# Normalisation in fourteen steps between the scores, decode ahead of a chunk's low part, and a constant block set by ScalarE

## The chip, the cores and the metric

The kernel runs on one core of a Trainium2 chip. The metric is the device time of the whole program in microseconds (us), as the median of several runs. The engines are TensorE (PE; its weight loads are PEld), VectorE (DVE), ScalarE (ACT), GpSimd (POOL) and SyncE (SP), which here only issues DMAs. Each works its own instructions in order, and they meet at semaphores. SBUF is the on-chip memory, a PSUM bank takes the result of matmuls.

## The reference, cut to what matters

The input x is (4, 1024, 256), four batches of 1024 tokens.

```python
xn = (x - mean(x)) / sqrt(var(x) + 1e-5)              # over the 256 features, eps in the root
q, k, v = split(xn @ w_attn + b_attn)                 # 16 heads of 16
a = softmax(causal(q @ k.T / 4)) @ v
attn = a @ w_proj + b_proj
Wg, Wu, Wd = dequant_nvfp4(packed, scales)            # 4-bit codes, one scale for 32 values
gate, up = xn @ Wg.T, xn @ Wu.T                       # 2048 wide
gelu = tanh(0.79788 * (gate + 0.044715 * gate**3)) * gate * 0.5 + gate * 0.5
out = x + attn + (gelu * up) @ Wd.T
```

Everything is float32 in the reference. The kernel keeps that precision by splitting operands into a high and a low part and adding three products.

## The kernel before

**One list orders everything.** `program_steps` (L89) writes one list of steps by hand. Every engine walks the same list and issues its own instructions of each step, so two steps that stand in some order in the list stand in that order on every engine that takes part in both. There is no planner with costs.

**Unpacking (first part).** Twelve chunks of packed weights (order in `UNPACK`, L51) are decoded. A step `codes` has SyncE load the packed chunk k+3 (after VectorE has read chunk k), VectorE turn codes into 8-bit floats with five operations (L650 to L661; for the first three also the scales, L665), and GpSimd multiply them by the scales (L530) into `WF`, two buffers. A step `unpack` has TensorE transpose the chunk in two halves (L841), ScalarE copy the high part (L574) and VectorE subtract it to get the low part (L672). In the old order `unpack(k)` stands ahead of `codes(k+2)`. GpSimd's product of chunk k+2 also waits for the transposes of chunk k, as they read the same buffer.

**The FFN runs beside all of it.** `ffn_pieces` (L72) cuts it into pieces, six for each pair of 128-column tiles and each unit of 256 tokens, 128 pairs in all: TensorE's gate and up products (L822), then ScalarE's copy, square and tanh (L615 to L625), VectorE's two products (L781, L787), GpSimd's product with up (L556), ScalarE's high part (L631), GpSimd's low part (L561), and TensorE's down product (L972), which waits for both parts. `PIECES_UNPACK`, `PIECES_QKV` and `PIECES_AT` say how many pieces have been issued at each point of the list; 64 are by the end of the part before the scores, and 53 fall to a group such as G=5 (a little over 1.6 groups have 88), 48 to G=7.

**Normalisation.** A batch has four units of 256 tokens. A step `ln_stats` is one block on VectorE: two statistics (L684), two aggregates (L687), twelve operations on two numbers a partition for the inverse root (`inverse_root`, L230 to L238), each of which waits for the one before through a semaphore, and two that apply it (L691). A step `ln_turn` transposes the unit on TensorE (L856) and splits it (L585, L696); for later batches SyncE also stores it (L439) to be fetched by ScalarE's queue. Batch 0 is normalised at the start: unit 0 before unpacking, units 1 to 3 after it, mixed with the q/k and v products. The next batch is normalised inside the second group of the current one, G=1, 5 and 9.

**Between unpacking and the scores** the list has 60 entries. The attention weights are split (`split_attn`, L579 and L677, five pieces as one block); `fold_bias` (in unpacking, at chunk 6) spreads the v bias into rows (L723) and multiplies it with w_proj (L893). Four q/k parts are made: product (L867), bias (L705), three splits into bf16 (`qk_first`, `qk_rest`, `qk_second`, `qk_third`: L597, L710, L601, L536) and a spill to DRAM (L448). The splits of a part share one buffer, so `qk_first` of the next waits until the spill has landed. `stage` (L459) loads q and k of a group back, and the first scores wait for it.

**Attention groups.** G = 0 to 15 are four heads of one batch each. A group's list has 96 entries (half-slots): 48 weight products (L918) with exponentials (L609), masks on GpSimd (L550), value products (L933), and the 48 score products of the next group (L885) through two PSUM banks, whose maxima VectorE takes (L734, L736) before the bank is free. `at(e)` is entry 2e. For unit u the load stands at entry 2 + 22u, the statistics at 8 + 22u and the turn at 20 + 22u.

**Constants.** At the start VectorE fills 32 partitions of `KS` (8192 columns) with ones (L644), one of five fills for which TensorE waits before its first instruction. ScalarE's queue first issues the three loads of the scales.

## Time and profile before

| what | us |
| --- | --- |
| median of 3 runs | 1337.15 (1336.78 to 1346.41) |
| the profiled execution | 1338.82, its span 1337.1 |
| busy: TensorE, VectorE, ScalarE, GpSimd | 1174.1, 872.0, 737.4, 504.5 |

The span is the time from the first to the last instruction of the profiled execution; 1.7 us lie around it. Busy times can't be added up, as the engines work side by side. In the rows below a line number such as L736 is that of the kernel before. A stretch `a:b` counts from the start of the span. PEclk is TensorE's granted clock as a share of 2.4 GHz.

### The profile page before, as it was taken

Reading aid. Unit: us, or ns where it says so; the run is one execution under the profiler, and the core shown is the slowest. Engines: PE = TensorE matmul, PEld = TensorE weight load, DVE = VectorE, ACT = ScalarE, POOL = GpSimd, SP = SyncE. Lnnn points to the kernel's source line nnn. Section 1 sums busy time; section 2 is a strip of 40 time slices with the busy share of each in tenths; the row PEclk is TensorE's granted clock in tenths of the full one; section 3 lists DMA queues with packets and bytes.
Section 4 is the critical chain, followed back from the end, with each engine's and each line's share of the span. In section 5 each row is a group of like instructions: output and inputs, shape, how many; then the busy total and the mean of one; then the engine's idle time right before and its main releaser. Section 6 shows DMA issues by size and latency. Waiting matters only on the chain.

```text
span 1337.1 us, 22863 instructions
## 1 busy us (share of the span) xinstructions
PE 1174.1 (88%) x8372; PEld 862.0 (64%) x8372; DVE 872.0 (65%) x2290; ACT 737.4 (55%) x1518; POOL 504.5 (38%) x469
## 2 busy tenths in 40 slices
PE   3357688987999999988999999988999999999997
PEld 3357576655677776765777776666666666666666
DVE  8546587758585757657585757657585767586623
ACT  2233334754566655655566655555666655566673
POOL 3442343432344333442344333442344233423342
PEclk9687889988999999988899999988999999999999
DMA  6100330231322103331322104331323023302011
GB/s 136 48 1 25 110 80 25 73 84 58 119 80 81 33 22 118 107 96 48 114 85 66 47 5 125 118 88 56 106 94 96 16 81 111 104 17 57 17 33 48
DMA packets 76463, 94.48 MB, mean 71 GB/s; under 512 B 12992, under 2 KB 63552, under 8 KB 76352
## 3 DMA queue, kind: packets, MB, share of 16 engines
q1 hardware_dynamic: 65616, 86.53, 21.5%
q10 hardware_dynamic: 10736, 6.49, 1.7%
q8 instruction: 67, 1.10, 0.3%
q14 instruction: 44, 0.36, 0.1%
HBM read 48.57 MB, written 44.04 MB: 69 GB/s over the span
## 4 chain that ended last, share of the span: by engine, by line
PE 60%; DVE 17%; DMA 6%; issue 3%; POOL 3%; ACT 2%; SPq 1%; POOLq 0%; ACTq 0%; DVEq 0%
PE bank L822 19%; PE bank L885 9%; PE bank L933 9%; PE bank L972 9%; PE bank L918 7%; PE bank L867 3%; DVE MX L734 3%; DVE bank L736 3%; DMA QS<-qk_parts 3%; PE bank L908 2%; DMA QF<-in_L_attn_encodings 2%; DVE A L787 1%; DVE A L781 1%; PE bank L877 1%; POOL A L556 1%
## 5 line engine op out<-in xcount | busy, mean ns | idle before, releaser
L609 ACT ACTIVATE PR<-bank 128x512 f32<-128x512 f32 (+3 forms) x768 | 368.8, 492 | 372.9 <-PE bank L918 370.5
L556 POOL TENSOR_TENSOR A<-A,U 128x512 f32<-128x512 f32 x128 | 165.0, 1289 | 409.1 <-DVE A L787 409.1
L736 DVE CUSTOM_DVE_ANT_0 bank<-bank,causal 128x128 f32<-128x128 f32 (+3 forms) x512 | 249.0, 494 | 106.9 <-PE bank L885 103.8
L885 PE MATMUL bank<-KS,QS 96*128 96x512 bf16 (+3 forms) x768 | 240.7, 338 | 61.3 <-DVE MX L736 28.1
L972 PE MATMUL bank<-WD,HI 128*128 128x256 f32 x1024 | 257.2, 317 | 31.8 <-POOL LO L561 31.7
L918 PE MATMUL bank<-QS,KS 99*128 99x512 bf16 (+3 forms) x768 | 256.7, 341 | 6.5 <-DMA QS<-MT 3.4
L822 PE MATMUL bank<-xT,WG 128*128 128x256 f32 x1536 | 257.3, 308 | 1.5 <-ACT A L617 1.5
L822 PE MATMUL bank<-xT,WU 128*128 128x256 f32 x1536 | 249.2, 301 | 1.4 <-DVE WU L672 1.3
L822 PEld LDWEIGHTS bank<-xT,WG 128*128 128x128 f32 x1536 | 216.8, 198 | 25.3 <-issue 14.0
L734 DVE TENSOR_REDUCE MX<-bank 128x1 f32<-128x512 f32 x256 | 175.9, 687 | 77.0 <-PE bank L885 75.2
L822 PEld LDWEIGHTS bank<-xT,WU 128*128 128x128 f32 x1536 | 208.2, 191 | 21.0 <-issue 9.8
L972 PEld LDWEIGHTS bank<-WD,HI 128*128 128x128 f32 x1024 | 182.5, 197 | 53.0 <-issue 44.8
L885 PEld LDWEIGHTS bank<-KS,QS 96*128 96x128 bf16 x768 | 72.8, 99 | 200.9 <-DVE MX L736 89.1
L561 POOL TENSOR_TENSOR LO<-A,HI 128x512 fp32r<-128x512 f32 x128 | 164.0, 1281 | 90.6 <-ACT HI L631 90.6
L933 PE MATMUL bank<-PR,V 128*17 128x512 f32 (+3 forms) x1536 | 165.0, 502 | 0.8 <-POOL PR L550 0.8
L550 POOL TENSOR_SCALAR_AFFINE_SELECT PR<-PR 128x512 f32<-128x512 f32 x128 | 91.3, 713 | 185.5 <-ACT PR L609 185.1
L972 PE MATMUL bank<-WD,LO 128*128 128x256 f32 x512 | 147.5, 288 | 0.0
L781 DVE SCALAR_TENSOR_TENSOR A<-A,G 128x512 f32<-128x512 f32 x128 | 95.7, 748 | 74.2 <-ACT A L617 74.0
L631 ACT ACTIVATE HI<-A 128x512 fp32r<-128x512 f32 x128 | 80.3, 628 | 99.7 <-POOL A L556 90.0
L787 DVE SCALAR_TENSOR_TENSOR A<-A,G 128x512 f32<-128x512 f32 x128 | 91.7, 716 | 29.4 <-ACT A L625 29.4
L972 PEld LDWEIGHTS bank<-WD,LO 128*128 128x128 f32 x512 | 101.2, 198 | 2.2
L918 PEld LDWEIGHTS bank<-QS,KS 99*128 99x128 bf16 x768 | 74.1, 99 | 44.1 <-ACT PR L609 12.1
(87 smaller groups left out, 1147.0 us busy)
## 6 DMA issues: line engine op xcount, KB each, us to landing
qk_parts<-PX SPq DMA_DIRECT2D x32, 384.0 KB, 2.6
KS<-qk_parts SPq DMA_DIRECT2D x32, 384.0 KB, 5.8
QS<-qk_parts SPq DMA_DIRECT2D x32, 384.0 KB, 6.6
qk_parts<-PX SPq DMA_DIRECT2D x32, 256.0 KB, 2.9
head_outputs<-OD SPq DMA_DIRECT2D x32, 256.0 KB, 2.0
xn_parts<-PX SPq DMA_DIRECT2D x12, 512.0 KB, 3.5
xT<-xn_parts ACTq DMA_DIRECT2D x12, 512.0 KB, 5.0
res<-in_L_attn_encodings SPq DMA_DIRECT2D x20, 256.0 KB, 3.3
```

The costliest lines, as they stand in the source:

```text
L556: nc.gpsimd.tensor_tensor(A[:, i % 2, :], A[:, i % 2, :], U[:], ALU.mult).then_inc(product, 1)
L561: nc.gpsimd.tensor_tensor(LO[:], A[:, i % 2, :], HI[:].bitcast(f32), ALU.subtract).then_inc(lo_done, 1)
L609: nc.scalar.activation(PR[:, t % 2, h, 0:512 - off], wbank[use % 2][:, 0:512 - off], ACT.Exp, scale=0.25).then_inc(w_free, 1)
L734: nc.vector.tensor_reduce(MX[:, row, 1:2], bank[:, 0:w], AX.X, ALU.max).then_inc(v_free, 1)
L736: nc.vector.tensor_tensor_reduce(out=bank[:, 0:w], in0=bank[:, 0:w], in1=causal[:, 512 - w:], scale=1.0, scalar=LOWEST, op0=ALU.add, op1=A ...
L781: nc.vector.scalar_tensor_tensor(out=a, in0=a, scalar=1.0, in1=G[:], op0=ALU.add, op1=ALU.mult).then_inc(cubed, 1)
L787: nc.vector.scalar_tensor_tensor(out=a, in0=a, scalar=1.0, in1=G[:], op0=ALU.add, op1=ALU.mult).then_inc(gelued, 1)
L822: last = nc.tensor.matmul(dst[:, nn * UNIT:(nn + 1) * UNIT], weights[:, wp, k, n * P:(n + 1) * P], xT[:, xp, k, tokens], start=(k == 0 and ...
L885: last = nc.tensor.matmul(dst[:, 0:k1 - k0], QS[0:KS_ROWS, g % 2, h, qb * P:(qb + 1) * P], KS[0:KS_ROWS, g % 2, h, k0:k1], start=True, sto ...
L918: nc.tensor.matmul(wbank[use % 2][:, 0:512 - off], KS[0:KM_ROWS, g % 2, h, j * P:(j + 1) * P], QS[0:KM_ROWS, g % 2, h, half * 512 + off:(h ...
L933: last = nc.tensor.matmul(pv[32 * h:32 * h + HD + 1, off:512], V1[:, j, g * GH + h, :], PR[:, t % 2, h, 0:512 - off], start=(j == 0), stop ...
L972: last = nc.tensor.matmul(acc[:, tt * H:(tt + 1) * H], parts[xp][:, tokens], WD[:, wp, 2 * pair + nn, :], start=(pair == 0 and nn == 0 and ...
```

## The change

The inverse root is cut into twelve steps. With the moments ahead and the application behind, a unit is fourteen steps, which stand one to an entry of the list. In the groups they fill entries 8 + 22u to 21 + 22u, and the turn moves to 24 + 22u, where the load of the next unit stands right behind it. In batch 0, units 1 to 3 are normalised while weights are unpacked, five steps or four behind each chunk, with turns at chunks 4, 7 and 10. The attention split goes piece by piece behind chunks 2 to 6, and the bias rows are written at chunk 3, with `fold_bias` left at chunk 6. `codes(k+2)` stands ahead of `unpack(k)`. The stretch before the scores has 46 entries and nothing of these left in it; the loads of x stand at its front. ScalarE fills the constant block behind its DMA issues. VectorE's helper `link` no longer waits by itself; a wait stands where the next operation needs the result.

```diff
-PIECES_UNPACK = (0, 4, 8, 10, 12, 16, 21, 26, 31, 35, 36, 40)
+PIECES_UNPACK = (0, 4, 8, 11, 12, 18, 24, 29, 33, 36, 36, 42)
...
-    def norm_steps(entries, at, b, u, gap):
-        entries[at].append(("ln_stats", b, u))
-        entries[at + gap].append(("ln_turn", b, u))
+    def norm_steps(b, u):
+        return [("ln_moments", b, u), *(("ln_root", b, u, r) for r in range(ROOT_STEPS)), ("ln_apply", b, u)]
...
-    steps += [*(("ln_load", 0, u) for u in range(NU)), ("codes", 0), ("ln_stats", 0, 0), ("codes", 1), ("ln_turn", 0, 0)]
+    first, *others = norm_steps(0, 0)
+    steps += [*(("ln_load", 0, u) for u in range(NU)), first, ("codes", 0), *others, ("codes", 1), ("ln_turn", 0, 0)]
+    between = {1 + 3 * (u - 1) + n: norm_steps(0, u)[5 * n:5 * n + 5] for u in range(1, NU) for n in range(3)}
     for k in range(NC):
-        steps.append(("unpack", k))
         if k + 2 < NC:
             steps.append(("codes", k + 2))
-        if k == 6:
+        steps.append(("unpack", k))
+        steps += between.get(k, [])
+        if k in (4, 7, 10):
+            steps.append(("ln_turn", 0, (k - 1) // 3))
+        if 2 <= k < 7:
+            steps.append(("split_attn", k - 2))
+        if k == 3:
+            steps.append(("fold_rows", 0))
+        elif k == 6:
             steps += [("fold_bias", 0), ("load_x", 0), ("load_x", NU)]
...
-    entries = [[] for _ in range(60)]
-    entries[0] += [("ln_stats", 0, 1), ("split_attn",)]
-    entries[4].append(("ln_turn", 0, 1))
-    norm_steps(entries, 8, 0, 2, 8)
-    norm_steps(entries, 20, 0, 3, 8)
-    for n, at in enumerate((6, 14, 30, 40)):
+    entries = [[] for _ in range(46)]
+    entries[0] += [("load_x", u) for u in range(1, NU)]
+    for n, at in enumerate((0, 10, 20, 30)):
         qk_steps(entries, at, 0, n)
-    for j, at in enumerate((10, 12, 18, 22, 32, 34, 36, 38)):
-        entries[at].append(("v", 0, j))
-    entries[44] += [("load_x", u) for u in range(1, NU)]
-    entries[58] += [("stage", 0, 0), ("stage", 0, 1)]
+    for j in range(TT):
+        entries[4 + 4 * j].append(("v", 0, j))
+    entries[-1] += [("stage", 0, 0), ("stage", 0, 1)]
...
-                    norm_steps(entries, 2 * (4 + 11 * u), b + 1, u, 12)
+                    for n, step in enumerate(norm_steps(b + 1, u)):
+                        entries[2 * (4 + 11 * u) + n].append(step)
+                    at(12 + 11 * u).append(("ln_turn", b + 1, u))
...
+            ones = KS[KS_ROWS:P].rearrange("p s h t -> p (s h t)")
+            act.wait_ge(consts_made, 2)
+            nc.scalar.activation(ones, ident[KS_ROWS:P, 0:1].to_broadcast([P - KS_ROWS, 2 * GH * S]), ACT.Copy,
+                                 bias=1.0, scale=0.0).then_inc(made, 1)
...
-            nc.vector.memset(KS[KS_ROWS:P, :, :, :], 1.0).then_inc(made, 1)
...
-                inverse_root(nc, link, rs[:, 0, :], rs[:, 1, :], mv[:, :, 1])
+                elif s[0] == "ln_root":
+                    r = s[3]
+                    var, root, work = mv[:, :, 1], rs[:, 0, :], rs[:, 1, :]
+                    dve.wait_ge(dve_step, linked[0])
+                    if r == 0:
+                        link(nc.vector.tensor_scalar(var, var, EPS, None, ALU.add))
...
```

## Rows read from the trace of the kernel before

**Rows 1.** Busy by stretch (start:end, length, busy us, PEclk, DMA), before the scores

```profile
0.00:108.60 108.60, 49.38 (x320) 46.51 (x320) 66.47 (x124) 31.09 (x57) 42.66 (x34) 0.81 0.25 57
108.60:118.00 9.40, 4.77 (x28) 4.33 (x29) 7.84 (x26) 5.31 (x11) 1.29 (x1) 0.74 0.00 1
118.00:169.60 51.60, 33.58 (x212) 30.88 (x213) 26.20 (x63) 16.33 (x30) 14.74 (x12) 0.83 0.32 99
```

**Rows 2.** Busy time by stretch, attention groups G=1, G=5 and G=7

```profile
269.50:352.90 83.40, 68.14 (x465) 46.48 (x463) 57.77 (x183) 42.12 (x87) 23.29 (x22) 0.90 0.24 70
565.30:650.80 85.50, 73.18 (x527) 53.92 (x525) 59.15 (x187) 45.40 (x94) 27.99 (x27) 0.92 0.24 72
725.50:793.80 68.30, 66.44 (x514) 49.91 (x514) 42.87 (x114) 43.12 (x91) 26.08 (x24) 1.00 0.13 35
```

**Rows 3.** Waits of TensorE, 180 to 1330 us (total, times, longest)

```profile
PE bank L885 <- DVE MX L736: 28.1, 20, 5.5
```

**Rows 4.** Timeline (start us, us, instruction, [idle <- releaser]) at a unit's normalisation

```profile
284.10 0.75 DVE L684 BATCH_NORM_STATS2 stats<-QF 128x6 f32<-128x256 f32 x2 [1.21 <-DMA QF<-in_L_attn_encodings]
...
289.01 0.61 PE L885 MATMUL bank<-KS,QS 96*128 96x512 bf16 x1 [4.79 <-DVE MX L736]
```

**Rows 5.** Busy time by stretch, behind that gap

```profile
289.00:291.00 2.00, 1.99 (x10) 0.29 (x10) 2.00 (x6) 0.49 (x1) 0.77 (x1) 0.50 0.03 8
```

**Rows 6.** Timeline of TensorE, twelve FFN matmuls at full clock

```profile
154.31 1.57 PE L822 MATMUL bank<-xT,WU 128*128 128x256 f32 x12
```

**Rows 7.** The timelines of SyncE and VectorE, a unit's load and its statistics

```profile
299.63 0.39 SPq L434 DMA_DIRECT2D QF<-in_L_attn_encodings  x1
...
303.50 0.75 DVE L684 BATCH_NORM_STATS2 stats<-QF 128x6 f32<-128x256 f32 x2
```

**Rows 8.** The timelines of GpSimd and VectorE at 123 us

```profile
123.05 1.29 POOL L561 TENSOR_TENSOR LO<-A,HI 128x512 fp32r<-128x512 f32 x1 [3.21 <-ACT HI L631]
...
123.17 1.19 DVE L234 TENSOR_SCALAR rs<-rs 128x2 int32<-128x2 int32 x1
```

**Rows 9.** One line after 260 us: duration ns min/median/max

```profile
L232 DVE TENSOR_SCALAR mv<-mv x12: 168/169/1118, 285.2 to 949.4; 128x2 f32<-128x2 f32 x12
```

**Rows 10.** The timeline of VectorE, low parts of a chunk

```profile
94.28 1.29 DVE L672 TENSOR_TENSOR WD<-bank,WD 128x512 fp32r<-128x512 f32 x2 [7.58 <-ACT WD L574]
```

**Rows 11.** The timeline of GpSimd, the FFN's subtraction behind a chunk's product

```profile
99.94 1.26 POOL L561 TENSOR_TENSOR LO<-A,HI 128x512 fp32r<-128x512 f32 x1
```

**Rows 12.** The timeline of TensorE, waits while weights are unpacked

```profile
63.46 2.04 PE L893 MATMUL bank<-WP,OT 128*128 128x256 f32 x4 [10.71 <-DVE OT L723]
...
89.32 0.55 PE L972 MATMUL bank<-WD,HI 128*128 128x256 f32 x1 [12.08 <-POOL LO L561]
...
101.35 0.55 PE L972 MATMUL bank<-WD,HI 128*128 128x256 f32 x1 [5.19 <-POOL LO L561]
```

**Rows 13.** The timeline of VectorE, the constant block

```profile
3.35 6.88 DVE L644 MEMSET KS<- 32x8192 bf16 x1 [1.76 <-issue]
```

**Rows 14.** Groups by line and shape (busy us, mean ns | idle before)

```profile
L609 ACT ACTIVATE PR<-bank 128x512 f32<-128x512 f32 x384 | 225.4, 600 | 198.0 <-PE bank L918 196.7
...
L609 ACT ACTIVATE PR<-bank 128x128 f32<-128x128 f32 x128 | 34.0, 277 | 53.1 <-PE bank L918 52.9
```

**Rows 15.** The timeline of TensorE, its first instruction

```profile
17.65 1.09 PE L856 MATMUL bank<-ident,res 128*128 128x128 f32 x4 [17.65 <-DVE res L691]
```

**Rows 16.** DMA issues: KB each, us from issue to landing

```profile
PR<-in_L_ffn_up_scales ACTq DMA_DIRECT2D x1, 64.0 KB, 17.0
```

**Rows 17.** Timelines of TensorE and ScalarE, first q/k product to scores

```profile
118.03 2.90 PE L867 MATMUL bank<-xT,WA 128*128 128x512 f32 x6 [0.84 <-DVE xT L696]
...
148.28 0.63 ACT L597 ACTIVATE PX<-QF 128x512 bf16<-128x512 f32 x1 [4.66 <-DVE QF L705]
...
157.12 0.63 ACT L597 ACTIVATE PX<-QF 128x512 bf16<-128x512 f32 x1 [4.45 <-DMA qk_parts<-PX]
...
169.63 0.48 PE L885 MATMUL bank<-KS,QS 96*128 96x128 bf16 x2 [7.78 <-DMA QS<-qk_parts]
```

More of the change, by code:

```diff
@@ L227, in program_steps @@
     return steps
-def inverse_root(nc, step, out, work, var):
-    step(nc.vector.tensor_scalar(var, var, EPS, None, ALU.add))
-    step(nc.vector.tensor_scalar(work.bitcast(i32), var.bitcast(i32), 1, None, ALU.logical_shift_right))
-    step(nc.vector.tensor_scalar(out.bitcast(i32), work.bitcast(i32), -1.0, float(0x5F375A00), ALU.mult, ALU.add))
-    for _ in range(3):
-        step(nc.vector.scalar_tensor_tensor(out=work, in0=out, scalar=-0.5, in1=out, op0=ALU.mult, op1=ALU.mult))
-        step(nc.vector.tensor_tensor(work, work, var, ALU.mult))
-        step(nc.vector.scalar_tensor_tensor(out=out, in0=work, scalar=1.5, in1=out, op0=ALU.add, op1=ALU.mult))
 def build(nc, x_in, w_attn, b_attn, w_proj, b_proj, gate_w, gate_s, up_w, up_s, down_w, down_s, out):
@@ L688, in _ @@
                     link(last)
-                    inverse_root(nc, link, rs[:, 0, :], rs[:, 1, :], mv[:, :, 1])
+                elif s[0] == "ln_root":
+                    r = s[3]
+                    var, root, work = mv[:, :, 1], rs[:, 0, :], rs[:, 1, :]
+                    dve.wait_ge(dve_step, linked[0])
+                    if r == 0:
+                        link(nc.vector.tensor_scalar(var, var, EPS, None, ALU.add))
+                    elif r == 1:
+                        link(nc.vector.tensor_scalar(work.bitcast(i32), var.bitcast(i32), 1, None,
+                                                     ALU.logical_shift_right))
+                    elif r == 2:
+                        link(nc.vector.tensor_scalar(root.bitcast(i32), work.bitcast(i32), -1.0, float(0x5F375A00),
+                                                     ALU.mult, ALU.add))
+                    elif r % 3 == 0:
+                        link(nc.vector.scalar_tensor_tensor(out=work, in0=root, scalar=-0.5, in1=root, op0=ALU.mult,
+                                                            op1=ALU.mult))
+                    elif r % 3 == 1:
+                        link(nc.vector.tensor_tensor(work, work, var, ALU.mult))
+                    else:
+                        link(nc.vector.scalar_tensor_tensor(out=root, in0=work, scalar=1.5, in1=root, op0=ALU.add,
+                                                            op1=ALU.mult))
+                elif s[0] == "ln_apply":
+                    b, u = s[1:]
+                    tile = tokens_of(b, u)
+                    dve.wait_ge(dve_step, linked[0])
                     for t in range(2):
```

29 lines of the change are left out of this document (16 added, 13 removed).

## The prediction, made before the changed kernel ran

> **What bounds the kernel now.** I read busy time by stretch first, then who keeps TensorE waiting, then single waits in the timelines. Before the first scores, at 169.6 us, TensorE is busy 49.38, 4.77 and 33.58 us in three stretches of 108.6, 9.4 and 51.6 us [rows 1]: there other things are the bound. Later it is the bound itself. One attention group (G=7, 725.5 to 793.8 us) has it busy 66.44 of 68.3 us at clock 1.00 [rows 2]. Three groups stand out, G=1, G=5 and G=9, those in which the next batch is normalised: 83.4 us for G=1, 85.5 for G=5 (G=9 repeats it within 1 us), with 15.3 and 12.3 us of TensorE idle and mean clocks of 0.90 and 0.92 [rows 2]. The waits name the cause: the scores' matmul waits 28.1 us in total for the instruction that reads out the maxima [rows 3], in long pieces. One in full: the statistics of a unit start at 284.10, after 1.21 us of waiting for a DMA; the whole normalisation follows back to back, the next maximum comes behind it, and TensorE restarts at 289.01 after 4.79 us idle [rows 4]. Its next 2 us run at clock 0.50, which is 1.2 GHz [rows 5].
>
> **Part 1, normalisation in the groups.** No instruction goes away; what goes is the block. How much is removable? G=5 against G=7: 85.5 - 68.3 = 17.2 us. The work of TensorE differs little: 5 more FFN pieces of some 0.7 us (twelve matmuls, two pieces, take 1.57 us with their fill [rows 6]), +3.5; four sets of transposes, +1.4; six v products of the same six matmuls less, -4.2; in all +0.7. Removable: 16.5 us, and as much for G=9. G=1 has fewer pieces, so I take its own row: idle 15.3 less the 1.9 that G=7 has too, and lost clock 0.10 x 83.4 = 8.3, less some 1.7 that fell into idle time: 20. Low clock that runs over into the group after G=5 adds 3. Ceiling: 56 us.
>
> What stays, per batch? First, the moments (statistics and aggregates, about 1.05 us) still come as one block, for unit 0 still behind a late DMA: 1.21 + 1.05, of which the two score banks absorb some 0.6 (a stop of 5.4 us, 1.21 and the 4.2 of the block, gave a gap of 4.79 [rows 4]): 1.7 us. Second, the turn of a unit moves four half-slots later while the next unit's load stands behind it on SyncE, and the next moments do not move. At full pace a half-slot is 68.3/96 = 0.71 us, so the moments come 4.3 us after the load's turn in the order; but the load now waits for the turn's transpose, copy and subtraction and the store ahead of it, some 2.4 us, and then needs 3.3 to 3.9 to land. Before, it was issued at 299.63 for statistics at 303.50, just in time [rows 7]. I expect VectorE to stand 1.3 us before each of units 1 to 3, TensorE half of it: 2 us. Third, clock lost after these gaps: 1.3. Fourth, VectorE held by GpSimd: a step of 0.17 us on two elements took 1.19 us, and it ended with the GpSimd subtraction that had begun just before it [rows 8]. In a block the steps starve GpSimd, so few are held (one of the twelve first steps after 260 us, 1.118 us against 0.169 [rows 9]); spread out, they meet it at work. GpSimd works 23 to 28 us in such a group [rows 2], 14 to 18 turns of its 1.28 us products among it; 58% of these lie in the 56 of 96 half-slots with steps, and each may hold VectorE 0.8 us: 7 to 9 us more on top of 57.8 and 59.2 us [rows 2], in a group of 65 to 70. That still fits; I charge 1.5. Residue 1.7 + 2 + 1.3 + 1.5 = 6.5 us a batch, 19 for three. **Term: 56 - 19 = 37 us.** Bounds: 19 (rival 1) and 50 (only the moments of unit 0 remain).
>
> The Trainium skill, page "GPSIMD Engine Reference", Specifications, says that GpSimd shares its SBUF interfaces with VectorE, with contention where VectorE's instruction runs in a two-port mode or reads two SBUF inputs. By that rule every root step is exposed wherever GpSimd works. The trace agrees for the row shown [rows 8].
>
> **Part 2, unpacking.** In the old order VectorE subtracts the low parts of chunk k before it decodes chunk k+2; GpSimd multiplies chunk k+2 only then, and the FFN's own subtraction on GpSimd stands behind that product. The low parts of one chunk wait 7.58 us for ScalarE until 94.28 [rows 10], decode follows, then the product, so that the FFN subtraction starts at 99.94 [rows 11] and TensorE's down product at 101.35, after 5.19 us idle. The same loop gives 12.08 us at 89.32 (and a third of 5.5 us earlier), and the bias fold waits 10.71 us for rows that VectorE writes late [rows 12]: 33 us of TensorE idle in 108.6. With decode first, GpSimd's product needs only the transposes of chunk k, and the fold's rows are written three chunks earlier. Against that, VectorE gets three units of 4.2 us, 2.7 us of attention split and three turns of 0.65, 17 us, and loses the fill of 6.88 us [rows 13]. It was busy 66.5 of 108.6 [rows 1]; 66.5 - 6.9 + 17 is 77, and with 5 us held by GpSimd and 5 until the first data land, unpacking cannot end before 87. No gain, 108.6, is the other end. Stepping through the order chunk by chunk I find VectorE nearly full until about 60 us and with slack after: the fold's wait and the two late stalls go for the most part (28 us), and 15 of the 17 us of new VectorE work come back as delay. I take 95.6, **term 13 us**.
>
> The constant block: ScalarE takes 0.600 us for 512 columns and 0.277 for 128 [rows 14], 0.84 ns a column, 7.1 us for 8192 (at worst 16 x 0.60 = 9.6). It can start behind its DMA issues and table load at 9.3, ends at 16.4 (18.9), and TensorE's first instruction, at 17.65 before [rows 15], waits for it. VectorE is free 7 us earlier, but its decode of the second chunk needs scales that landed 17.0 us after their issue [rows 16], so the time goes in waiting. Zero, between -1.3 and +1.5.
>
> **Part 3, up to the scores.** From 108.6 to 118.03 the normalisation of unit 1 and the split stood ahead of the first q/k product; now the FFN products of one pair do, 3.4 us: **6 us**. From 118.03 to 169.63 runs the chain of four q/k parts [rows 17]. The last part's first copy starts at 157.12 and the scores 12.5 us later, after the spill and the staging DMA; that stays. Ahead of it stand 3.8 us (product and bias) and three rounds of copies, remainders and a spill that must land; the one round that no normalisation disturbed took 8.84 (148.28 to 157.12 [rows 17]). I take 9: 3.8 + 27 + 12.5 = 43.3 against 51.6, **8 us** (3, if the FFN's steps stretch each round by 1.7; 13 at 7.3 a round). The loads of x now go ahead on SyncE while nothing behind them is due: zero.
>
> Sum: 13 + 6 + 8 + 37 = 64 us, from the profiled execution's 1338.8: 1274.8. The median of the runs lies 1.7 lower: 1273.
>
> **Rivals.** (1) *VectorE becomes the bound of the three groups.* If nearly every GpSimd product of a group holds it 1.0 us and DMA waits are 1.5 us, its 58 to 60 us of work become 76 to 80. For: 57.8 us in a group that should shrink to 65 leave little room. Against: a hold is short, and two banks cover it. The groups give 19, the total is 46: 1291 us. (2) *Unpacking does not shorten*, because 17 us of new work replace the waits one by one. For: each chunk passes VectorE twice. Against: the largest stalls lie where VectorE itself waits 7.58 us. Total 51: 1286 us. (3) *Slower: every root step is held.* Place: 48 steps a group, 144 in three. At 1.0 us each VectorE needs 106, 107 and 108 us, 321 against 255 now: +66, less the 27 from the start: +39, 1376 us. It decides from 0.73 us a step on. By the skill's page named above a hold would follow each GpSimd turn. Against: GpSimd is busy a third of a group [rows 2], so most steps cannot meet it. (4) *The change does not do what it says*: a late load or the order of the banks keeps both places as they are, 1320 to 1345 us.
>
> **Chances.** Forecast 0.60, rival 1 0.18, rival 2 0.13, rival 3 0.03, rival 4 0.06, 0.04 of it within 1%. About 1% is what a measurement of this kernel can tell from no change. Range: low end with 38 us at the start and 50 in the groups, 1249; high end with rivals 1 and 2 together, 14 + 19 = 33 us, 1304. Outside are rivals 3 and 4 and a tenth at the two ends. Faster by over 1%: 0.93; within: 0.04; slower: 0.03.
>
> **What would show it.** Right: G=1, 5 and 9 at 64 to 74 us, clock 0.97 or more, no wait for maxima above 2.5 us, root steps of 0.17 us with some of 0.5 to 1.2, statistics that wait for their DMA in most of the twelve units; the end of unpacking near 96, the first q/k product near 99, the first scores near 143. Wrong: VectorE over 90% busy in these groups (rival 1); a down product after 60 us that still waits 5 us for GpSimd (rival 2); q/k rounds of 11 us.

## The result: 1281.2 us, and where the 57 us came from

The changed kernel takes 1281.2 us (median of four runs, 1281.1 to 1286.8). The kernel before took 1337.0 beside it (four runs, 1334.6 to 1346.4). The ratio is 0.958, with a 95% interval of 0.953 to 0.963. The forecast was 1273 us with a range of 1249 to 1304. The profiled execution took 1281.22 us against 1338.82 before, 57.6 us less where the sum said 64. The same file was run a second time among the experiments and took 1277.8 us, ratio 0.953.

The reading starts with the busy time by stretch in the changed kernel. Columns are as in [rows 1]. The first three stretches answer to [rows 1], the next three to [rows 2]: G=1, G=5 and G=7.

```profile
0.00:99.20 99.20, 56.66 (x332) 53.78 (x332) 84.31 (x185) 42.69 (x66) 40.88 (x35) 0.85 0.31 70
99.20:102.20 3.00, 2.90 (x24) 2.93 (x25) 0.75 (x2) 2.19 (x4) 0.78 (x1) 1.00 0.03 5
102.20:141.00 38.80, 27.65 (x206) 25.82 (x204) 15.82 (x25) 15.39 (x28) 14.74 (x12) 0.90 0.36 113
241.50:316.30 74.80, 65.83 (x465) 45.85 (x464) 55.06 (x174) 41.77 (x86) 23.11 (x22) 0.95 0.27 79
533.60:608.20 74.60, 69.27 (x525) 51.67 (x523) 58.27 (x179) 46.71 (x97) 29.21 (x29) 0.98 0.28 82
679.80:747.90 68.10, 66.34 (x513) 49.84 (x512) 42.89 (x114) 43.08 (x91) 26.15 (x24) 1.00 0.12 35
```

The end of unpacking, which is VectorE's last low part of a chunk as 108.6 is in [rows 1], moved from 108.6 to 99.2 us, the first q/k product from 118.0 to 102.2, the first scores from 169.6 to 141.1. That is 28.6 us at the start. G=1 fell from 83.4 to 74.8 us and G=5 from 85.5 to 74.6; G=9 fell from 86.0 to 75.5. That is 29.9 us. G=7, in which nothing is normalised, is as long as before. The clock of G=1 rose from 0.90 to 0.95 and that of G=5 from 0.92 to 0.98. The remaining groups and the tail together lost 0.9 us, so start and three groups make up the whole difference. Inside that sum G=6 is 3.2 us shorter, G=3 is 3.4 longer and G=2 is 1.5 longer.

The waits of TensorE between 180 and 1240 us (engine, line, what it waited for: total, times, longest), where [rows 3] had 28.1 us in 20 waits with a longest of 5.5:

```profile
PE bank L913 <- DVE MX L764: 14.7, 16, 3.2
PE bank L913 <- DMA QS<-qk_parts: 12.5, 9, 2.9
```

The wait for maxima halved but did not vanish, and its longest piece is 3.2 us. The timelines show why: first TensorE's restart at a unit of G=1, then VectorE and GpSimd at the same unit.

```profile
258.29 0.39 PE L913 MATMUL bank<-KS,QS 96*128 96x512 bf16 x1 [2.12 <-DVE MX L764]
...
256.32 0.75 DVE L686 BATCH_NORM_STATS2 stats<-QF 128x6 f32<-128x256 f32 x2 [1.49 <-DMA QF<-in_L_attn_encodings]
...
258.77 0.17 DVE L703 TENSOR_SCALAR rs<-rs 128x2 int32<-128x2 int32 x1
...
259.78 1.24 DVE L706 SCALAR_TENSOR_TENSOR rs<-rs 128x2 f32<-128x2 f32 x1
260.94 0.68 DVE L762 TENSOR_REDUCE MX<-bank 128x1 f32<-128x512 f32 x1
...
259.62 1.39 POOL L554 TENSOR_TENSOR A<-A,U 128x512 f32<-128x512 f32 x1 [6.32 <-DVE A L815]
```

The steps now stand singly between the maxima (L762 is one) and other work, as the change says. A gap of 4.79 us [rows 4] is one of 2.12. Two costs are left, and both were terms of the forecast. VectorE stands 1.49 us for the unit's load, with the next maxima behind it. Then the root step at 259.78 takes 1.24 us for 128x2 elements: it starts while GpSimd's product runs (259.62 to 261.01) and ends with it. The steps at 258.09 and 258.77, with GpSimd idle, take 0.16 and 0.17.

VectorE's normalisation lines after 230 us, grouped (busy us, mean ns of one | idle before, releaser), the changed kernel:

```profile
L706 DVE SCALAR_TENSOR_TENSOR rs<-rs 128x2 f32<-128x2 f32 x36 | 16.8, 467 | 0.5
L686 DVE BATCH_NORM_STATS2 stats<-QF 128x6 f32<-128x256 f32 x24 | 9.0, 418 | 9.4 <-DMA QF<-in_L_attn_encodings 9.3
...
L709 DVE TENSOR_TENSOR rs<-rs,mv 128x2 f32<-128x2 f32 x36 | 6.4, 179 | 0.5
```

The steps of L706 and the statistics in the kernel before:

```profile
L236 DVE SCALAR_TENSOR_TENSOR rs<-rs 128x2 f32<-128x2 f32 x36 | 5.8, 161 | 1.2
L684 DVE BATCH_NORM_STATS2 stats<-QF 128x6 f32<-128x256 f32 x24 | 9.0, 416 | 4.7 <-DMA QF<-in_L_attn_encodings 4.6
```

All 144 root steps together rose from 24.4 to 40.4 us of VectorE, and 11 of these 16 us lie in one line of code, L706. In the changed kernel 24 of the 144 steps took over 0.25 us, in the kernel before one did. The wait of the statistics for their load doubled, from 4.6 to 9.3 us.

A third cost came with the spreading. The last unit's apply step now comes so late in batch 1 that the transposes of the turn wait for it, in what is counted as G=2 (a group's length is measured from the transposes of its row maxima, so this turn falls behind the mark):

```profile
322.21 0.63 PE L884 MATMUL bank<-ident,QF 128*128 128x128 f32 x4 [2.13 <-DVE QF L718]
```

The kernel before has no such wait. G=2 takes 70.0 us there, 71.5 here, and 72.9 in the second trace of the changed kernel, which has the same wait.

### The profile page after: what moved, and what is told of

It is laid out like the page before. It is cut to its first block, busy times and chain, and to the rows that moved or that the text cites. A ratio compares the mean times of both kernels' runs of the same rounds, so it can differ in the third digit from the quotient of the medians.

```text
span 1279.5 us, 22862 instructions
## 1 busy us (share of the span) xinstructions
PE 1163.7 (91%) x8372; PEld 859.1 (67%) x8372; DVE 875.0 (68%) x2289; ACT 746.1 (58%) x1519; POOL 503.3 (39%) x469
## 4 chain that ended last, share of the span: by engine, by line
PE 60%; DVE 20%; DMA 9%; POOL 3%; issue 3%; ACT 2%; SPq 1%; POOLq 0%; ACTq 0%; DVEq 0%
PE bank L850 18%; PE bank L1000 9%; PE bank L913 9%; PE bank L961 9%; PE bank L946 7%; DVE MX L762 4%; DVE bank L764 3%; PE bank L895 3%; DMA QS<-qk_parts 3%; DMA QF<-in_L_attn_encodings 3%; PE bank L936 2%; DVE A L815 2%; DMA PR<-in_L_ffn_up_scales 1%; DVE A L809 1%; PE bank L905 1%
## 5 line engine op out<-in xcount | busy, mean ns | idle before, releaser
L850 PE MATMUL bank<-xT,WG 128*128 128x256 f32 x1536 | 252.6, 304 | 0.2 <-DVE WG L674 0.2
L850 PEld LDWEIGHTS bank<-xT,WG 128*128 128x128 f32 x1536 | 212.5, 194 | 22.7 <-issue 13.3
L762 DVE TENSOR_REDUCE MX<-bank 128x1 f32<-128x512 f32 x256 | 175.8, 687 | 65.0 <-PE bank L913 63.0
L559 POOL TENSOR_TENSOR LO<-A,HI 128x512 fp32r<-128x512 f32 x128 | 164.4, 1284 | 87.1 <-ACT HI L633 86.9
L913 PEld LDWEIGHTS bank<-KS,QS 96*128 96x128 bf16 x768 | 72.8, 99 | 185.1 <-DVE MX L764 77.7
L548 POOL TENSOR_SCALAR_AFFINE_SELECT PR<-PR 128x512 f32<-128x512 f32 x128 | 91.6, 716 | 186.8 <-ACT PR L611 186.4
```

What stands on the lines that cost most here:

```text
L559: nc.gpsimd.tensor_tensor(LO[:], A[:, i % 2, :], HI[:].bitcast(f32), ALU.subtract).then_inc(lo_done, 1)
L762: nc.vector.tensor_reduce(MX[:, row, 1:2], bank[:, 0:w], AX.X, ALU.max).then_inc(v_free, 1)
L850: last = nc.tensor.matmul(dst[:, nn * UNIT:(nn + 1) * UNIT], weights[:, wp, k, n * P:(n + 1) * P], xT[:, xp, k, tokens], start=(k == 0 and ...
L913: last = nc.tensor.matmul(dst[:, 0:k1 - k0], QS[0:KS_ROWS, g % 2, h, qb * P:(qb + 1) * P], KS[0:KS_ROWS, g % 2, h, k0:k1], start=True, sto ...
```

## The experiments

The theory after the first comparison: the gain has two parts that hardly touch, start and groups; what the groups still lack is two costs, loads that come late behind the turn, and root steps held by GpSimd. The rivals: one of the parts does all the work, or the lost time sits in something else (the staging of q and k, the moments, the apply step). Lengths of a group are the distance between TensorE's transposes of the row maxima, read from each kernel's own timeline. The experiments ran in four batches; each ratio is to the kernel before in its own batch (1339.8, 1339.0, 1341.1 and 1342.5 us). Eight traces of kernels that share the changed start have their first scores at 138.5 to 143.9 us, so a difference of a few us there says nothing.

### One part alone

**groups_only**: the kernel before, with the fourteen steps and the later turn in the groups of batches 1 to 3 alone. Batch 0 keeps the old order. This version and ahead_only are written with the changed kernel's single steps and its helper `link`, which no longer waits by itself.

```
-                    norm_steps(entries, 2 * (4 + 11 * u), b + 1, u, 12)
+                    for n, step in enumerate(norm_steps(b + 1, u)):
+                        entries[2 * (4 + 11 * u) + n].append(step)
+                    at(12 + 11 * u).append(("ln_turn", b + 1, u))
```

> The kernel before with one part of the change: in the attention groups the normalisation is fourteen steps and the turn stands four half-slots later; everything before the first scores is as it was. Theory (the two places add up, as the traces before and after show 28.6 us gained before the first scores and 29.1 us behind them): 1337 - 29 = 1308 us, 1305 to 1312. Rival A (the gain in the groups needs the other phase between engines that the new start gives): less than 20 us, 1317 or more. Rival B (the gain of the groups is larger alone, because the new start shifts it to waits elsewhere): 1295 to 1303, near the 37 us that were forecast.

1304.97 us, ratio 0.974 (0.972 to 0.976): 34.8 us. The first scores stay at 169.5 us, so the helper alone is worth nothing at the start; G=1, 5 and 9 take 73.0, 74.2 and 75.4.

**start_only**: the changed kernel with the groups' normalisation put back into one block.

```
-                    for n, step in enumerate(norm_steps(b + 1, u)):
-                        entries[2 * (4 + 11 * u) + n].append(step)
-                    at(12 + 11 * u).append(("ln_turn", b + 1, u))
+                    entries[2 * (4 + 11 * u)] += norm_steps(b + 1, u)
+                    entries[2 * (4 + 11 * u) + 12].append(("ln_turn", b + 1, u))
```

> The changed kernel with the normalisation of later batches put back into one block at its old place, the turn too; the start is the new one. Theory (two places add up): first scores at 141 us as in the changed kernel, 1281 + 29 = 1310 us, 1306 to 1313. Rival (the gain at the start is given back later, because TensorE only meets the same score waits earlier): 1320 us or more.

1319.2 us, ratio 0.983 (0.981 to 0.986): 20.6 us. First scores at 141.2; G=1, 5 and 9 back at 84.0, 85.8 and 88.9. So neither part does the whole. The two gains add up to 55.4 us, where the whole gives 56 to 63. The time missed the 1306 to 1313 us of the theory and lies at the edge of the rival's 1320: 28.4 us at the first scores became 20.6 at the end: G=3 and G=9 are each 3 us longer than in the kernel before. In each of them one scores matmul waits for staged q and k, 2.48 and 2.49 us, where the kernel before waits 0.51 and 0.31. The wait in G=3 in the timelines of this kernel, of the kernel before, and of groups_only, which has the old start:

```profile
409.38 0.22 PE L912 MATMUL bank<-KS,QS 96*128 96x128 bf16 x1 [2.48 <-DMA QS<-qk_parts]
434.93 0.22 PE L885 MATMUL bank<-KS,QS 96*128 96x128 bf16 x1 [0.51 <-DMA QS<-qk_parts]
429.35 0.22 PE L906 MATMUL bank<-KS,QS 96*128 96x128 bf16 x1 [2.52 <-DMA QS<-qk_parts]
```

So G=3 can have the long wait (and 71.0 us) without the new start.

**ahead_only**: the kernel before, with nothing but the decode of chunk k+2 in front of chunk k's low part.

```
-        steps.append(("unpack", k))
         if k + 2 < NC:
             steps.append(("codes", k + 2))
+        steps.append(("unpack", k))
```

> The kernel before with one part of the change: the decode of chunk k+2 stands ahead of the low part of chunk k; normalisation, split, bias rows and the constant fill stay at their old places. Theory (the loop through ScalarE's copy, VectorE's low part, decode, GpSimd's product and the FFN's subtraction is what costs while weights are unpacked): the 12.08 and 5.19 us waits go, the 10.71 us wait for the bias rows stays or grows, unpacking ends 10 to 18 us earlier, 1337 - 14 = 1323 us. Rival (decode order is worth little by itself; the gain of the start comes from moving normalisation and split out of the stretch before the scores): 1332 to 1338 us.

1326.94 us, ratio 0.991 (0.988 to 0.993): 12.8 us. First scores at 153.1, which is 16.6 us earlier; unpacking ends at 92.1. TensorE's wait of 12.08 us for the FFN's subtraction [rows 12] is one of 7.26 at 78.73, that of 5.19 one of 1.34. The bias fold still waits 6.50 us. That is for rows which the changed kernel writes three chunks earlier, and there the wait is gone. Here too 4 us of the start are missing at the end.

**decode_behind**: the changed kernel without that swap.

```
+        steps.append(("unpack", k))
         if k + 2 < NC:
             steps.append(("codes", k + 2))
-        steps.append(("unpack", k))
```

> The changed kernel with one part undone: the decode of chunk k+2 stands behind the low part of chunk k again, all else as changed. Theory (decode ahead carries most of the start's gain, as alone it brought the first scores 16.6 us forward, and the added VectorE work in between makes the old order dearer still): the first scores 14 to 20 us later, 1281 + 16 = 1297 us. Rival (with normalisation and split in between, VectorE is near full and the order of its work matters little): 1281 to 1287 us.

1296.25 us, ratio 0.969 (0.965 to 0.972). First scores at 160.2, 19.2 us later than in the changed kernel; at the end it costs 14 to 20 us, by which of the changed kernel's two ratios is taken. The first scores are still 9.4 us earlier than in the kernel before: that is what the rest of the new start gives without the swap. No run divides this rest further. TensorE's waits while weights are unpacked, first in this kernel:

```profile
47.05 0.55 PE L1000 MATMUL bank<-WD,HI 128*128 128x256 f32 x1 [13.35 <-POOL LO L559]
...
66.65 0.55 PE L1000 MATMUL bank<-WD,HI 128*128 128x256 f32 x1 [4.41 <-POOL LO L559]
...
93.24 0.55 PE L1000 MATMUL bank<-WD,HI 128*128 128x256 f32 x1 [5.58 <-POOL LO L559]
108.88 0.55 PE L1000 MATMUL bank<-WD,HI 128*128 128x256 f32 x1 [7.36 <-DVE WD L674]
```

then in the changed kernel (waits under 1.5 us are left out):

```profile
42.16 0.55 PE L1000 MATMUL bank<-WD,HI 128*128 128x256 f32 x1 [6.79 <-POOL LO L559]
54.59 2.59 PE L850 MATMUL bank<-xT,WU 128*128 128x256 f32 x12 [4.38 <-DVE WU L674]
58.85 0.55 PE L1000 MATMUL bank<-WD,HI 128*128 128x256 f32 x1 [1.67 <-POOL LO L559]
68.29 0.36 PE L1000 MATMUL bank<-WD,HI 128*128 128x256 f32 x1 [1.92 <-POOL LO L559]
78.50 0.35 PE L1000 MATMUL bank<-WD,HI 128*128 128x256 f32 x1 [2.44 <-POOL LO L559]
91.39 0.55 PE L1000 MATMUL bank<-WD,HI 128*128 128x256 f32 x1 [5.08 <-DVE WD L674]
```

The waits for GpSimd's subtraction (L559), after the first of them, are 4.4 to 5.6 us each with the decode behind (a row left out at 80.02 has 5.45) and 1.7 to 2.4 with the decode in front; the first falls from 13.35 to 6.79. This is the mechanism that Part 2 named. What is left of them at the end is VectorE's own low part (L674), behind the new work.

**fill_vector**: the changed kernel with the constant block set by VectorE, as before.

```
-            nc.scalar.activation(ones, ident[KS_ROWS:P, 0:1].to_broadcast([P - KS_ROWS, 2 * GH * S]), ACT.Copy,
-                                 bias=1.0, scale=0.0).then_inc(made, 1)
+            nc.vector.memset(KS[KS_ROWS:P, :, :, :], 1.0).then_inc(made, 1)
```

> The changed kernel with the constant block filled by VectorE again. Theory (the second decode waits for its scales until 17.9 us in any case, so 6.9 us of fill take the place of that wait): 1281 us, 1279 to 1284, the first scores within 2 us of 141. Rival (the first unit's normalisation and both decodes are pushed behind the fill and the start is 3 to 6 us later): 1284 to 1287 us.

1279.14 us, ratio 0.956 (0.953 to 0.959), between the two results of the changed kernel, 0.958 and 0.953. The first scores come at 142.6 us. The move to ScalarE is worth nothing that can be measured here, where the interval is some 4 us to each side. The instruction itself in the changed kernel's timeline of ScalarE, and TensorE's first one, now 1.5 us earlier than in [rows 15]:

```profile
9.04 7.02 ACT L569 ACTIVATE KS<-ident 32x8192 bf16<-32x8192 f32 x1
...
16.16 1.09 PE L884 MATMUL bank<-ident,res 128*128 128x128 f32 x4 [16.16 <-ACT KS L569]
```

### The two costs left in the groups

**loads_early**: the loads of the next batch's units issued before their turn in the order. Units 0 and 1 go at the end of the group ahead, units 2 and 3 at half-slots 26 and 48.

```
+        if g == 0 and b + 1 < B:
+            entries[80].append(("ln_load", b + 1, 0))
+            entries[84].append(("ln_load", b + 1, 1))
...
-                    at(1 + 11 * u).append(("ln_load", b + 1, u))
+                    if u >= 2:
+                        entries[26 + 22 * (u - 2)].append(("ln_load", b + 1, u))
```

> The changed kernel with the loads of the next batch's units issued earlier: units 0 and 1 near the end of the group before, units 2 and 3 right behind the transposes that free their buffer. Theory (what was left of the waits in the three groups is partly the DMA, 9.1 us of VectorE in eight waits, behind which TensorE stops 2.1 to 3.2 us for the first unit of each batch): no wait of the statistics for a DMA, TensorE gains 2 us for a first unit and 0.5 to 1 for the others, 8 us in all: 1273 us, 1270 to 1276. Rival (the rest is VectorE held by GpSimd and its plain load, so the DMA wait is only replaced by the next one): 1279 to 1282 us.

1269.19 us, ratio 0.947 (0.945 to 0.949), 8 to 14 us under the changed kernel, a little more than expected. No statistics wait for a DMA any more. G=1, 5 and 9 take 69.9, 71.6 and 72.9 us. Busy time of G=1 and G=5 in this kernel:

```profile
242.10:312.00 69.90, 62.43 (x466) 43.33 (x464) 54.98 (x174) 41.72 (x86) 23.10 (x22) 1.00 0.26 80
525.40:597.10 71.70, 68.18 (x527) 51.25 (x525) 58.06 (x179) 46.74 (x97) 29.38 (x29) 1.00 0.27 82
```

The clock is at 1.00 in both. The busy time of TensorE in G=1 is 3.4 us less than in the changed kernel, for the same matmuls, because none runs at the lower clock.

**no_roots**: loads_early without the twelve root steps of batches 1 to 3 (moments and apply stay). The later batches are then normalised with the roots that batch 0 left, so this prices the steps only.

```
-                    for n, step in enumerate(norm_steps(b + 1, u)):
+                    for n, step in ((0, ("ln_moments", b + 1, u)), (13, ("ln_apply", b + 1, u))):
```

> The kernel with the early loads, and the twelve root steps of batches 1 to 3 left out (these batches are scaled by an old root; only the time is read). It prices what is left of the normalisation in the groups: 40 us of VectorE in 144 steps, 16 of them held by GpSimd. Theory (VectorE is at 75% in these groups, so spread steps cost TensorE little): 1269 less 3 to 6 us, 1263 to 1266. Rival 1 of the prediction (VectorE is the bound there, every microsecond taken from it comes back): less 20 us and more, under 1250.

1255.44 us, ratio 0.940 (0.935 to 0.944), so 0.0078 of 1339, 10.4 us, under loads_early. This lies between the theory (1263 to 1266) and rival 1 (under 1250), and neither holds. The trace has its first scores 4.0 us earlier than that of loads_early, though the edit doesn't touch the start, so the groups are the better measure: G=1, 5 and 9 take 65.9, 69.6 and 69.8 us, 9.1 less than in loads_early, and the nine groups from G=1 to G=9 together 10.8 less. G=1 of this kernel:

```profile
238.60:304.50 65.90, 61.43 (x465) 43.42 (x465) 48.19 (x133) 41.30 (x86) 23.23 (x23) 1.00 0.28 85
```

VectorE is 6.8 us less busy in this group and TensorE's group is 4.0 us shorter. VectorE was not full (79% busy in loads_early), yet its extra time came through in part. Between 180 and 1240 us the waits of the scores' matmul for maxima fell from 12.6 us in loads_early to 6.8, and the transposes' wait of 2.1 us for the last apply is gone. The run takes away the steps whole, held time and own time, so it doesn't say how much of the 10.8 us is the hold.

**roots_by_three**: loads_early with three root steps to an entry, so that they meet GpSimd less often.

```
-                        entries[2 * (4 + 11 * u) + n].append(step)
+                        entries[2 * (4 + 11 * u) + (n + 2) // 3 * 3].append(step)
```

> The kernel with the early loads, and in the groups the root steps in fours entries instead of twelve: three to an entry, each group of three back to back. Same instructions. Theory (what spread steps cost is in good part that each may meet GpSimd at work; three at a time meet it a third as often, and 0.6 us in a row is covered by the two score banks): VectorE's time in the root steps falls from 41 us to 30 or less, 1269 less 3 to 5 us. Rival (the cost lies in VectorE's own time on these steps, however they are placed): the held time falls but the kernel's does not, 1267 to 1271.

1289.97 us, ratio 0.962 (0.959 to 0.964): 20 us worse than loads_early, which neither expectation had. The edit did a second thing that I had not weighed: the apply step moved two entries later and came right ahead of the turn. TensorE's waits between 180 and 1240 us:

```profile
PE bank L888 <- DVE QF L722: 20.0, 11, 3.0
```

That is the unit's transposes waiting for the apply, 1.8 us at a time; in loads_early it is one wait of 2.1 us. So the time tells nothing of the grouping, but the steps' own records do:

```profile
L715 DVE SCALAR_TENSOR_TENSOR rs<-rs 128x2 f32<-128x2 f32 x36 | 9.9, 274 | 1.2
L710 DVE SCALAR_TENSOR_TENSOR rs<-rs 128x2 f32<-128x2 f32 x36 | 9.2, 256 | 0.0
```

L713, between them, has a mean of 235 ns. Here all three places in a cluster are held, 25 of the 144 steps took over 0.25 us as in loads_early, and together they take 36.1 us for 41.4. The next run leaves the apply where it was.

**three_in_place**: three root steps at entries 1, 4, 7 and 10, and the apply at 13, where it was.

```
-                        entries[2 * (4 + 11 * u) + n].append(step)
+                        entries[2 * (4 + 11 * u) + (n + 2) // 3 * 3 - 2 * (n > 0)].append(step)
```

> The kernel with the early loads, and the twelve root steps of a unit in four groups of three at entries 1, 4, 7 and 10 behind the moments, with the application at entry 13 as in the changed kernel. The run before this one had put the application two entries later, so that TensorE's transposes waited 20 us for it. Theory (each step may meet GpSimd at work, and three in a row meet it less often): the root steps take 36 us or less of VectorE instead of 41, no wait of the transposes above 2.2 us, 1269 less 2 to 5 us, ratio to before 0.943 to 0.946. Rival (three in a row hold the next score up as much as three single holds do): ratio 0.947 to 0.951.

1271.81 us, ratio 0.947 (0.945 to 0.949), the same as loads_early. The steps that repeat in each iteration, in this kernel:

```profile
L710 DVE SCALAR_TENSOR_TENSOR rs<-rs 128x2 f32<-128x2 f32 x36 | 18.5, 515 | 0.0
...
L713 DVE TENSOR_TENSOR rs<-rs,mv 128x2 f32<-128x2 f32 x36 | 8.9, 246 | 1.3
...
L715 DVE SCALAR_TENSOR_TENSOR rs<-rs 128x2 f32<-128x2 f32 x36 | 5.8, 161 | 1.2
```

The hold stayed. Line L710, first of each three, takes 515 ns in the mean, the last of the three is free at 161, and all root steps together take 40.7 us of VectorE (41.4 in loads_early). Again 25 steps took over 0.25 us; six are second steps, five of them right behind a first step that was itself held. The ratio is in the rival's range, and the theory that three in a row meet GpSimd less often fell. In roots_by_three the holds lie on all three places, so it isn't always the first of a cluster that pays.

### What is left of the wait for staged q and k

**after_again**: the changed kernel once more, unaltered, to see whether the 2.9 us wait for staged q and k in G=3 belongs to it.

> The changed kernel once more, for a second trace. In its first trace the group G=3 took 71.3 us against 67.9 before, with a wait of 2.87 us for the staged q and k. Theory (when the staged q and k land varies from execution to execution; no part of the change touches it): in this trace another group, or none, has such a wait, G=1, 5 and 9 stay at 74 to 76 us, the time 1280 to 1284. Rival (the new order shifts the staging into other transfers at G=3): the wait of 2.5 us and more stands at G=3 again.

1277.8 us, ratio 0.953 (0.952 to 0.955). The first trace of the changed kernel had, at that place, this wait and the stretches behind it:

```profile
402.16 0.22 PE L913 MATMUL bank<-KS,QS 96*128 96x128 bf16 x1 [2.87 <-DMA QS<-qk_parts]
...
402.20:405.20 3.00, 3.00 (x17) 2.58 (x18) 2.02 (x7) 1.50 (x3) 0.00 (x0) 0.65 0.11 40
405.20:408.00 2.80, 2.80 (x18) 2.38 (x15) 2.42 (x7) 0.98 (x2) 0.51 (x1) 0.76 0.00 0
```

The second trace:

```profile
399.70 0.22 PE L913 MATMUL bank<-KS,QS 96*128 96x128 bf16 x1 [0.60 <-DMA QS<-qk_parts]
```

G=3 took 71.3 us in the first and 67.9 in the second. The same order of instructions gives both, so this one comes and goes from execution to execution, and a trace of one execution can be 3 us off the median for it.

**scores_later**: loads_early with a head's scores two slots later, which gives the staging more room.

```
-            first, last = (0 if G == 0 else 3), 39
+            first, last = (0 if G == 0 else 5), 41
```

> The kernel with the early loads, and in every group but the first the scores of the next group start and end two slots (four half-slots, 2.8 us) later. It tests what the first scores' wait for their staged q and k costs (up to 2.9 us in a group, and TensorE at half clock behind it). Theory (the wait and the low clock vanish, 1 to 3 us in each of some eight groups): 1269 less 6 to 12 us, 1257 to 1263. Rival (the landing is seldom late enough to matter, and the maxima's rows now come late for the next group's weights): 1267 to 1275 us.

1259.35 us, ratio 0.940 (0.937 to 0.944), 9 to 10 us better than loads_early. TensorE's waits between 180 and 1240 us in loads_early:

```profile
PE bank L917 <- DMA QS<-qk_parts: 9.7, 8, 2.0
...
PE bank L950 <- DMA QS<-MT: 3.0, 1, 3.0
```

and in scores_later:

```profile
PE bank L950 <- DMA QS<-MT: 10.0, 10, 3.0
...
PE bank L917 <- DMA QS<-qk_parts: 3.2, 3, 1.8
```

6.5 us of waits for the staging went, and 7 us of waits for the maxima's rows came in its place. The gain therefore isn't the sum of these waits. Between the two traces, 6.8 us apart, G=0 lost 3.3 us, the groups from G=1 to G=9 won 5.7, those after G=9 won 3.0, and most of the rest came before the first maxima. It is spread over many groups with no one wait that carries it, and where the 10 us come from stays open.

**best_nine**: loads_early, the scores two slots later except in G=0, and nine root steps, which is two iterations of the root in place of three.

```
-ROOT_STEPS = 12
+ROOT_STEPS = 9
...
+            first, last = (0, 39) if G == 0 else (5, 41)
```

> A candidate: early loads, scores two slots later in all groups but the first, whose scores keep their places (they took 66.6 us in the run before against 63.3), and nine root steps instead of twelve (one Newton iteration less). Theory: 1259 less 3 for the first group and less 3 for a quarter of the root steps (all twelve are worth 13.5): 1253 us, 1250 to 1256. Rival (the scores' later places leave VectorE less slack, so fewer steps bring nothing more): 1256 to 1259.

1254.8 us, ratio 0.935 (0.933 to 0.938). It is 23 us faster than the changed kernel in the same batch (1277.8) and the fastest version here that normalises every batch. Its gain over scores_later has two possible causes at once, the smaller number of steps and the order of G=0. The traces speak for the second: G=0 takes 63.3 us for 66.6, while G=1, 5 and 9 take 72.8, 70.5 and 70.2 us for 68.2, 70.1 and 69.9, so three steps fewer a unit shortened none of them. So it was in the groups as the rival had it. 27 of 108 steps took over 0.25 us, where scores_later has 28 of 144.

## Why the forecast held, and which of its steps did not

**Part 1, the groups.** The forecast said 37 us. The nine groups from G=1 to G=9 sum to 685.2 us before and 656.4 after, 28.8 less; in the second trace of the changed kernel it is 32.3, and groups_only gave 34.8 in the whole. The ceiling was nearly right. With early loads and without root steps the nine groups sum to 630.8, 54.4 less than before, where the text had 56. The run-over of the low clock into the group behind G=5 was there too: G=6 goes from 74.8 to 71.5 us, 3.3 for the 3 charged.

Of the residue, terms one to three (the late loads, the block of moments, the clock behind them) were charged 5.0 a batch, 15 in all. loads_early took 14.8 us out of the nine groups against the first trace and 11.3 against the second, with the moments left in. But 4.1 of the 14.8 lie in G=3, whose long wait comes and goes; in G=1, 5 and 9 it is 10.6 and 8.9. So the sum was charged somewhat high, and its inside is not as drawn. The text put a wait of 1.3 us before each of units 1 to 3, and these waits came as 1.71, 0.87 and 0 us in G=1, 0.20, 0.20 and 0 in G=5, and 0.29, 0 and 0 in G=9. Most of the time lay at unit 0: 1.49, 1.94 and 2.61 us. The new place of the load is as the text had it: it is issued right behind the turn's store on SyncE's queue.

```profile
289.78 0.32 SPq L437 DMA_DIRECT2D xn_parts<-PX  x1
290.20 0.38 SPq L432 DMA_DIRECT2D QF<-in_L_attn_encodings  x1
```

The step that failed is the fourth term, VectorE held by GpSimd. The size of the hold was right (1.24 us for a 0.17 us step), so was the number (8 to 10 turns of GpSimd a group forecast, 24 held steps in three groups measured), and its load on VectorE rather over than under: 7 to 9 us a group forecast, 5.3 measured. What was wrong is the charge for VectorE's spread work: 1.5 us a batch for the hold and nothing for the steps' own time, on the argument that it "still fits" into an engine that is not full. Taking the steps away brought 10.8 us in the nine groups, 3.6 a batch. How much of this is the hold stays open, as no run removes it alone. That and the ceiling's 1.6 us explain why 37 became 29 to 32. A share of busy time of about 80% did not hide this work from TensorE. The wait of 2.13 us for the last apply in batch 1 was no term of the forecast.

The Trainium skill, page "GPSIMD Engine Reference", Specifications, says that GpSimd and VectorE share SBUF interfaces and contend when VectorE's instruction runs in a two-port mode or reads two SBUF inputs. The trace agrees at 259.78 us in the changed kernel: the held step reads two SBUF inputs. The prediction drew from this that every root step is exposed, which goes further than the sentence it names: the first three of the twelve, one of them the step of [rows 8], read one input. They were held too, up to 1.12 us, but no row shows whether they ran in a two-port mode.

**Part 2, unpacking.** The forecast said 13 us, the trace has 9.4 (99.2 against 95.6). The swap of decode and low part does it, as ahead_only and decode_behind show from both sides, and the bias fold's wait went with the earlier rows. No run divides the miss of 3.6 us. The trace shows VectorE busy 84.3 of the 99.2 us, where the text reckoned 77 and 5 held; the 48 root steps of this part alone take 18.8 us, 0.39 each. TensorE's largest waits left are 6.79 us at 42.16, 4.38 at 54.59 and 5.08 at 91.39, two of them for VectorE's low part. The constant block was charged zero, and fill_vector gave nothing measurable; its 7.02 us on ScalarE stand against 7.1 from the width rows.

**Part 3, up to the scores.** The distance from the end of unpacking to the first q/k product fell by 6.4 us for the 6 forecast. The chain of the four q/k parts fell by 12.8 for 8, the term at the start that was mis-sized most. Here are the four first copies in ScalarE's timeline:

```profile
104.67 0.63 ACT L599 ACTIVATE PX<-QF 128x512 bf16<-128x512 f32 x1 [2.56 <-DVE QF L732]
112.53 0.63 ACT L599 ACTIVATE PX<-QF 128x512 bf16<-128x512 f32 x1 [2.99 <-DMA qk_parts<-PX]
119.57 0.63 ACT L599 ACTIVATE PX<-QF 128x512 bf16<-128x512 f32 x1 [3.52 <-DMA qk_parts<-PX]
128.23 0.63 ACT L599 ACTIVATE PX<-QF 128x512 bf16<-128x512 f32 x1 [3.28 <-DMA qk_parts<-PX]
```

The rounds take 7.86, 7.04 and 8.66 us, 23.6 for the 27 taken from the one round of 8.84 that I had called undisturbed [rows 17]. The piece ahead of them is 2.5 us for 3.8. The tail of 12.8 is as forecast at 12.5. The lower bound of the text's own range for a round, 7.3, was nearer than its value.

**The sum.** 13 + 6 + 8 came out as 9.4 + 6.4 + 12.8, 28.6 for 27. The 37 came out as 29. That the time came within 8 us of 1273 is in part luck: unpacking gave 3.6 us less and the chain of q/k parts 4.8 more, and the groups' 8 us too few are what is left.

**The signs.** Of the signs written for "right", these came: some root steps of 0.5 to 1.2 us among those of 0.17, statistics that wait for their load in most units (seven of twelve for 0.2 us or more), the first scores near 143 (141.1). These did not: the three groups at 64 to 74 us (74.8, 74.6 and 75.5), a clock of 0.97 or more in all of them (0.95 in G=1), no wait for maxima above 2.5 us (3.2), and the end of unpacking near 96 and the first q/k product near 99 (99.2 and 102.2). They show where the groups and unpacking gave less than forecast.

**The rivals.** VectorE as the bound of the groups (rival 1) gives 1291 us for 1281. Its sign, over 90% busy, isn't there: 55.06 of 74.8 and 58.27 of 74.6 us. Its cause, the hold, is real and cost more than I charged. Rival 2's 1286 us is nearer to the result than the forecast's 1273, but its mechanism isn't there: unpacking did shorten, by 9.4 us. Its sign, a down product after 60 us that waits 5 us for GpSimd, is absent; the one wait of 5.08 us at 91.39 is for VectorE's low part. Rival 3 needed 0.73 us a root step; the 144 steps took 40.4 us, 0.28 each. Rival 4 fell with the first trace.

**What wasn't foreseen** is that the start's gain shrinks on the way: 28.4 us at the first scores and 20.6 at the end in start_only, 16.6 and 12.8 in ahead_only. In both, waits for staged q and k in G=3 and G=9 are longer than in the kernel before (2.48 and 2.49, 1.62 and 1.57, for 0.51 and 0.31). groups_only has 2.52 in G=3 with the old start, and after_again shows that such a wait need not recur, so that the earlier start brings them about is not shown.

## What to carry to other kernels

A block of tiny instructions on an in-order engine is priced by what waits behind its last one. Taking it apart is worth the stall and the lost clock behind it, here 10 us in each of three groups, and its load, too, has to be issued early enough, on a queue where nothing that waits stands ahead. Extra time on an engine that is about 80% busy is not free: the root steps' 6.8 and 8.1 us of VectorE in G=1 and G=5 cost TensorE's groups 4.0 and 2.0. And a trace of one execution carries a few us that the next one doesn't, in the start as in a single wait: compare the stretch that the edit touches. Where an in-order engine both feeds another (decode) and cleans up behind it (low part), put the feeding first.

## What the runs showed of the hardware

A step of 0.16 us on 128x2 elements took up to 1.27 us when it started while GpSimd worked on 128x512, and ended with GpSimd's operation. In the changed kernel's groups all 24 steps of over 0.25 us end within 0.03 us of one: a product, a subtraction, or the mask (L548), which held L706 for 0.54 us at 607.39. A step with one input is among them (L698, 1.12 us at 295.48). Which steps meet one is mostly fixed by the order of the lists, not by chance: L706 has a mean of 467 ns and L709, one entry on, 179, and the second trace has 23 such steps and the same 16.8 to 16.9 us in L706. Three to an entry left 25 held steps in both orders tried, with 40.7 and 36.1 us for 41.4.

A wait of 2.87 us on TensorE was followed by stretches at 0.65 and 0.76 of the full clock, so part of each ran at 1.2 GHz and part at 2.4. The same wait doesn't cost the same clock in each execution. At the last turn of batch 1 TensorE waits 2.13 us in both traces of the changed kernel. The next 3 us ran at 1.00 in the first trace and at 0.59 in the second:

```profile
322.20:325.20 3.00, 2.99 (x28) 2.42 (x29) 1.76 (x3) 1.94 (x5) 0.00 (x0) 1.00 0.24 74
320.60:323.60 3.00, 3.00 (x17) 2.91 (x17) 1.77 (x3) 1.77 (x4) 0.00 (x0) 0.59 0.23 76
```

In loads_early, where no scores matmul waits over 1.0 us for maxima, G=1, G=5 and G=9 ran at 1.00 throughout.
